# A local transformer stage: the first weight blocks fetched ahead of the small vectors, and one output projection moved in the odd passes

**Profile.** How to read it: one execution, slowest core, us unless ns; L and a number is a source line. 1 busy time by engine, 2 the same in 40 slices (tenths; PEclk the granted TensorE clock), 3 DMA queues, 4 the chain that set the end, 5 groups by cost and what they waited for, 6 DMA issues and landing times. The chain is left out here.

```text
span 1025.7 us, 22518 instructions; the slowest of 8 cores (1012.3 to 1025.7 us)
## 1 busy us (share of the span) xinstructions
PE 965.0 (94%) x9146; PEld 658.0 (64%) x9146; DVE 588.4 (57%) x1324; ACT 496.6 (48%) x1049; POOL 428.0 (42%) x404
## 2 busy tenths in 40 slices
PE   9998998989999999999998999999998999899898
PEld 5675664435646576776767676775867576657645
DVE  3253764674274767657575666747665657562632
ACT  2323222533355655546664565647654765463332
POOL 1530230209353847347480666528471855290000
PEclk8999989999999999999999999999999999999999
DMA  8204300004013142133312243121512262233000
GB/s 227 73 1 112 121 1 1 0 23 125 3 39 81 45 139 83 33 94 96 83 43 60 67 114 108 32 68 37 161 52 67 59 170 62 67 85 109 1 1 11
DMA packets 57874, 70.64 MB, mean 69 GB/s; under 512 B 19568, under 2 KB 39980, under 8 KB 57516
## 3 DMA queue, kind: packets, MB, share of 16 engines
q1 hardware_dynamic: 57772, 69.21, 24.6%
HBM read 58.28 MB, written 0.26 MB: 57 GB/s over the span
## 5 line engine op out<-in xcount | busy, mean ns | idle before, releaser
L44 PE MATMUL l2f_ps<-l2f_in_wqkv,l2f_xs 128*128 128x512 f32 x272 | 154.2, 567 | 0.5 <-DVE l2f_sin_part L2393 0.4
L2586 POOL TENSOR_TENSOR l2f_w_low<-l2f_in_weight_slots,l2f_w 128x512 bf16<-128x512 f32 (+4 forms) x84 | 67.3, 810 | 163.5 <-ACT l2f_w L2677 163.5
L2573 POOL TENSOR_TENSOR l2f_by_token<-l2f_by_token,l2f_sin_part 128x512 f32<-128x512 f32 x90 | 114.8, 1284 | 26.8 <-DVE l2f_sin_part L2393 26.8
L2586 POOL TENSOR_TENSOR l2f_in_wqkv_low<-l2f_in_weight_slots,l2f_in_wqkv 128x512 bf16<-128x512 f32 x60 | 76.3, 1286 | 90.8 <-ACT l2f_in_wqkv L2677 90.5
L45 PE MATMUL l2f_ps<-l2f_in_wqkv_low,l2f_xs 128*128 128x512 bf16 x272 | 106.4, 391 | 0.0
L46 PE MATMUL l2f_ps<-l2f_in_wqkv,l2f_xs_low 128*128 128x512 bf16 x272 | 105.9, 390 | 0.0
L45 PE MATMUL l2f_ps<-l2f_lows,l2f_w 128*128 128x256 bf16 (+10 forms) x374 | 100.2, 269 | 0.0
L2581 POOL TENSOR_TENSOR l2f_by_token<-l2f_by_token,l2f_rnorm 128x512 f32<-128x512 f32 x90 | 92.6, 1044 | 8.1 <-ACT l2f_rnorm L2635 6.9
L2241 PE MATMUL l2f_ps<-l2f_qT,l2f_wo 128*128 128x256 f32 (+1 forms) x384 | 87.1, 377 | 3.1 <-ACT l2f_qT L2672 2.1
L2389 DVE TENSOR_TENSOR l2f_by_token<-l2f_ps,l2f_in_rotary 128x512 f32<-128x512 f32 x90 | 61.8, 687 | 46.0 <-ACT l2f_qk_squares L2619 44.8
L44 PE MATMUL l2f_ps<-l2f_xn_high,l2f_w 128*128 128x256 f32 (+7 forms) x242 | 80.4, 351 | 0.4 <-DVE l2f_lows L2455 0.4
(11 more groups left out here) (492 smaller groups left out, 2234.5 us busy)
## 6 DMA issues: line engine op xcount, KB each, us to landing
l2f_in_weight_slots<-in_L_ffn_Wqkv SPq DMA_DIRECT2D x72, 256.0 KB, 3.4
l2f_v_by_window<-l2f_v_by_window SPq DMA_DIRECT2D x40, 260.0 KB, 4.0
l2f_in_weight_slots<-in_L_ffn_W SPq DMA_DIRECT2D x36, 256.0 KB, 2.9
l2f_wo<-in_L_ffn_Wo SPq DMA_DIRECT2D x6, 1024.0 KB, 5.4
l2f_in_rotary<-in_rotary SPq DMA_DIRECT2D x6, 512.0 KB, 4.8
l0f_in_w<-in_L_ffn_W SPq DMA_DIRECT2D x2, 1024.0 KB, 10.9
l1f_in_weights<-in_L_ffn_w SPq DMA_DIRECT2D x2, 1024.0 KB, 8.6
l0x_in_wq<-in_L_xattn_w_q SPq DMA_DIRECT2D x1, 1024.0 KB, 7.6
```

Source lines behind the costliest of these rows:

```text
L44: pe.matmul(out, weights[0].bitcast(F32R), moving[0].bitcast(F32R), start=start, stop=False)
L2573: pool.tensor_tensor(part, part, tsn[:, n % 2, :], ALU.add).then_inc(rope_ready.sem, 1)
L2586: pool.tensor_tensor(low, raw, w, ALU.subtract).then_inc(done.sem, 1)
```

**Timings so far.**

| What | Value |
|---|---|
| Median of three runs | 1028.24 us |
| The profiled execution: its own time | 1027.89 us |
| The profiled execution: span of its slowest core (core 7) | 1025.7 us |
| Spans of the eight cores | 1012.3 to 1025.7 us |
| Busy on core 7: PE, DVE, ACT, POOL | 965.0, 588.4, 496.6, 428.0 us |
| The local transformer on core 7, by its first and last output sum | 339.4 to 942.7 us |

**Computes.**

```python
for i in range(6):
    x = attn_layer(shift_tokens(x), Wqkv[i], q_scale[i], k_scale[i], Wo[i]) + x
    x = ffn_layer(shift_tokens(x), ln_g[i], ln_b[i], W1[i], b1[i], W2[i], b2[i]) + x

# attn_layer: q, k, v = split(x @ Wqkv), 16 heads of 64; q and k normalised, scaled and rotated;
#   each window of 64 tokens looks at itself and the window before; softmax; @ Wo
# ffn_layer: xn = layernorm(x) * g + bln; a, gate = split(xn @ W1 + b1)
#   return (a * gelu(gate)) @ W2 + b2          # 682 hidden columns each
```

**Change tried.** Two things change. First, the first four feed-forward blocks of a layer (as many as there are slots) are issued right behind `spread_v`, ahead of the wait for `x_done` and of the seven small vectors; each waits for its own slot only. The other ten follow the vectors as before. Second, in the list "odd" on PE `out.1` moves from its place ahead of `values.3` to behind `outturn.2`.

```diff
         "odd": (
...
-            "outturn.1 out.0 out.1 values.3 outturn.2 out.2 outturn.3 P.k0a P.k1a out.3 P.q0b P.q1b P.q1a mean P.q0a P.k0b turn.k1a "
+            "outturn.1 out.0 values.3 outturn.2 out.1 out.2 outturn.3 P.k0a P.k1a out.3 P.q0b P.q1b P.q1a mean P.q0a P.k0b turn.k1a "
...
                 spread_v(l * B)
+                for n, blk in enumerate(ffn_blocks[:SLOTS]):
+
+                    if l:
+                        sp.wait_ge(qkv_low.sem, qkv_low.at(l - 1, len(qkv_blocks) - SLOTS + n + 1))
+                    else:
+                        sp.wait_ge(qkv_split.sem, qkv_split.at(1))
+                    load_block(l, n, blk, ffn_in, ffn_split, l)
                 sp.wait_ge(x_done.sem, x_done.at(l * B))
...
-                if l:
-                    sp.wait_ge(qkv_low.sem, qkv_low.at(l))
-                else:
-                    sp.wait_ge(qkv_split.sem, qkv_split.at(1))
-                for n, blk in enumerate(ffn_blocks):
+                for n, blk in enumerate(ffn_blocks[SLOTS:], SLOTS):
                     if n == 6:
                         carry_v(l * B + LAST)
                     load_block(l, n, blk, ffn_in, ffn_split, l)
```

**After the run.** Change in run time: -1.3%.

The kernel after takes 1012.56 us in the median of six executions; the kernel before, measured beside it, 1026.51 us. The ratio is 0.9869 with a 95% interval of 0.9837 to 0.9901, a gain of 13.4 us (10.2 to 16.7). Two of the six took 1129.44 and 1122.32 us because the cores of one die ran at a much lower granted clock; the ratio leaves them out. The profiled execution took 1012.41 us, and the slowest core's span is 1010.3 us.

The account below looks back on a forecast made before the run. PE bounds the kernel, waiting through ACT for late feed-forward blocks. Core 7 gains 14.2 and 2.1 us, to 1009.4; core 4 gains 7.5, to 1011.6; the slowest near 1011 plus 2.2 us gives 1013 us, range 1007 to 1022.

Parts of the forecast that it names:

- The fetch on core 7: Even passes 2 to 10: blocks issued early end ACT's weight waits and PE's lower clock behind them, gaining 14.2 us.
- The residue of pass 8: At `values.3` of pass 8, PE still waits about 1.0 us, as ACT must still do `ocopy.1` and `exps.3`.
- The waits of up to 1 us: At `hf.4` in list "even", block 4 may land late; taken at 0, with 5 x 1 us kept for the range.
- the clock came back: Behind core 7's waits in passes 4, 6, 8 and 10, PE's lower clock goes: 1.7 us each, half in pass 10.
- The largest term: Pass 4 of core 7: early blocks gain 4.5 us, 2.7 us of PE's wait and 1.8 us of clock.
- The odd passes: Passes 1, 3 and 5: moved `out.1` covers the copy PE awaits at `out.2`, 0.7 us each, 2.1 us together.
- the 0.04 us of slack: At `values.3` in odd passes, `out.0` alone ends 0.04 us after `exps.3`, so no new wait was counted.
- The step that failed: Core 4 would gain 7.5 us, to 1011.6 us, and so put the slowest core near 1011 us.
- The clock that stays (1): Rival: PE's lower clock does not come back; core 7 gains only 10.2 us, time 1018 us; chance 0.17.
- The wait that moves to block 4 (2): Rival: PE waits as long at block 4; only the odd passes gain, 2.1 us, time 1026 us; chance 0.08.
- `values.3` (3): Rival: in odd passes `values.3` waits for all of `exps.3`, 3.3 us lost, time 1018 us; chance 0.05.
- POOL's subtractions (4): Rival: POOL's earlier subtractions hold DVE's division by the softmax sums, 24 us in five passes, time 1042 us; chance 0.04.

Follow-up runs that it names:

- the order on ACT: The kernel before, with the first roundings of weights put behind `exps.3` on ACT in passes 0, 2, 4, 6, 8 and 10; ratio 1.0079 to the kernel before.
- e_eight: The kernel after, with `exps.3` of pass 8 moved ahead of `hf.1` and `ocopy.1` on ACT; ratio 0.9893 to the kernel before.

**Why the prediction was right, and where it was not.**

The predicted 1013 us and the measured 1012.56 lie 0.4 us apart, but not all of the working behind the number held.

**The fetch on core 7: held, pass by pass.** Fronts of the profiled executions, core 7, before less after: pass 2, 19.85 - 18.82 = 1.0 us (predicted 1.0); pass 4, 4.5 (4.5); pass 6, 3.8 (4.0); pass 8, 2.5 (2.8); pass 10, 2.3 (1.9). Pass 0 lost 0.3 where I had 0. The sum of the six is 13.8 us, predicted 14.2. The residue of pass 8, predicted at 1.0 us, is 0.81:

```profile
773.34 0.74 PE L2214 MATMUL l2f_ps<-l2f_v_by_window,l2f_sin_part 128*64 128x65 f32 x16 [0.81 <-ACT l2f_sin_part L2664]
```

The waits of up to 1 us that I had held possible at block 4 in the list "even" did not come: on core 7 one wait of ACT for feed-forward blocks is left, 0.8 us at `hf.6` of pass 8, and the longest on any core, 1.4 us, lengthened no front of passes 2 to 8. On core 7 the clock came back, also in pass 10, where I had counted half. One reading in the working was off: by the earlier trace rows the blocks lie ready at about 545.4 us (540.76, four issues of 0.4 us, 2.9 us to landing), some 12 us before 556.94 and not 15; nothing hung on it.

**What I took for the kernel was this execution.** The largest term, 4.5 us in pass 4, is not in the second trace of the kernel before at all. One trace showed me a wait; it could not show me that it hangs on SP issues that take 3.2 us at one time and 4.8 at another. In pass 4 a first block issued by 4.77 us behind `exact.0` cost nothing, one at 5.21 us cost 1.4 us and more. So steep a step is not SP's lateness alone, and here the mechanism of my term fell short. Block 1 (128 rows of 680 bytes) comes in 128 packets; the trace's packets show when they ended. Pass 4, eight cores, us behind `exact.0`:

```
trace              block 0 issued   120 of 128 ended   last 8 ended     instruction packet
before, first       5.21 to 5.91     7.77 to 8.66      9.09 to 10.26    began 6.82 to 7.68, ended 8.13 to 8.86
before, second      4.32 to 4.77     6.79 to 7.29      6.90 to 7.35     began 7.42 to 7.82
```

In the first trace the last eight packets, a sixteenth of them, came 0.65 to 1.98 us after the rest on every core, and a packet of 16384 bytes that brings instructions was under way while the block came in; on cores 0, 3, 4 and 6 the first of the eight began within 0.02 us of that packet's end. In the second trace that packet began when the block was there. On core 7 the difference is 1.98 us, so by my estimate from these rows some 2 of the 4.02 us of ACT's wait are this meeting of two transfers, which SP's lateness only brought about. That one of the 16 DMA engines carried both is argued from the sixteenth; the packets do not name an engine. Elsewhere lateness alone was enough: in pass 2 of the second trace a block issued at 4.70 us, with no such lag of the last eight, cost 0.8 us, as SP then took 1.6 us for that issue. Fetched early, the blocks escape both.

**The odd passes: right mechanism, too small.** Each of the three gained 0.95 us on every core (19.73 to 18.78), 2.85 us in all, where I had 0.7 and 2.1 from the idle time at `out.2`. The other 0.25 us a pass stand in no row of waits; ends of matmuls are modelled, so an idle time read between two of them is only near the truth. `values.3` did not wait for `exps.3`, as the 0.04 us of slack said.

**The step that failed: which core is slowest, and by how much.** I had core 4 gain 7.5 us and set the time by it, at 1011.6 us of span. It came to 1002.4 us, and core 5, second slowest before at 1023.2 us, I had not looked at. Core 4's even fronts gave 106.25 - 99.19 = 7.1 us (I had 5.4) and its odd ones 2.8, so 9.9; the remaining 6.8 us of the 16.7 are not of the change: its `exact.0` of pass 0 began 4.5 us earlier, and passes 7, 9 and 11 were 1.8 us shorter. Core 7 likewise began 4.6 us earlier. Such starts change without any change of the kernel: in the first trace of the kernel before cores 4, 5 and 7 began at 316.6 to 316.9 us and the others at 309.2 to 312.2, in the second core 0 was last at 316.9 and core 7 began at 309.9. The time was set by core 3, which began early too, but spent 59.3 us in passes 7, 9 and 11, where the other seven needed 53.6 to 55.6, and 2.6 us more than they in pass 10. Its rows in pass 9, and the windows behind them and in pass 10:

```profile
811.32 0.38 PE L2182 MATMUL l2f_ps<-l2f_qT,l2f_kT 64*64 64x128 f32 x6
813.36 1.03 PE L2182 MATMUL l2f_ps<-l2f_qT,l2f_kT 64*64 64x128 f32 x34 [1.66 <-issue]
814.32 0.39 PE L2194 MATMUL l2f_ps<-l2f_max_by_head,l2f_minus_one_of_head 4*128 4x256 bf16 x4
815.45 2.02 PE L2214 MATMUL l2f_ps<-l2f_v_by_window,l2f_qk_squares 128*64 128x65 f32 x32 [0.74 <-ACT l2f_qk_squares L2664]
...
815.30:818.30 3.00, 2.85 (x38) 2.25 (x42) 1.22 (x4) 1.74 (x5) 1.64 (x2) 0.50 0.51 138
...
866.60:873.20 6.60, 6.06 (x87) 4.82 (x80) 1.42 (x6) 3.16 (x11) 1.92 (x3) 0.50 0.09 15
```

PE stops in the middle of a group of matmuls, for nothing that a row of another engine shows, runs on at half clock, and meets the lower clock again in pass 10. Without its excess over the other cores, some 7 us, core 3 would stand near 1003 us, and core 5 with 1006.6 would be the slowest. So the gain was larger than I had for most cores, and a term that my sum did not hold took it back; that both came to 1013 us is partly luck.

**The rivals.** The clock that stays (1): not so, on core 7 all four stretches went. The wait that moves to block 4 (2): no, though the order on ACT showed that it does move there when the first blocks are rounded late. `values.3` (3): no wait. POOL's subtractions (4): they do come beside other work of DVE, but what they lengthen is the instruction behind `xs`, and the division not at all. DVE and POOL in pass 4 of core 3, and the same DVE line with POOL at rest in pass 3:

```profile
554.74 0.49 DVE L2352 TENSOR_SCALAR l2f_xs<-x 128x256 fp32r<-128x256 f32 x2
555.27 1.72 DVE L2374 TENSOR_TENSOR l2f_xs_low<-x,l2f_xs 128x256 bf16<-128x256 f32 x2
...
550.56 0.43 DVE L2419 TENSOR_TENSOR l2f_by_token<-l2f_ps,l2f_recip 128x256 f32<-128x256 f32 x1
...
550.24 1.78 POOL L2589 TENSOR_TENSOR l2f_w_low<-l2f_in_weight_slots,l2f_w 128x512 bf16<-128x512 f32 x2 [21.03 <-ACT l2f_w L2680]
...
555.04 1.67 POOL L2589 TENSOR_TENSOR l2f_w_low<-l2f_in_weight_slots,l2f_w 128x512 bf16<-128x512 f32 x2 [0.22 <-ACT l2f_w L2680]
...
493.63 0.76 DVE L2374 TENSOR_TENSOR l2f_xs_low<-x,l2f_xs 128x256 bf16<-128x256 f32 x2
```

`xs_low` takes 1.72 us instead of 0.76, `xs` its 0.49, and the division that PE waits for, with POOL at work from 550.24 to 552.02, the 0.42 to 0.43 that it takes without. The Trainium skill, "SBUF — State Buffer", section "Who interferes with whom", has it so: two inputs in SBUF contend with a GpSimd instruction that reads there, and one does not, outside the two-port modes; the trace agrees, with 1.72 for `xs_low` and 0.43 for the division.

**A small price that I had not seen.** Pass 0's front is 18.88 to 19.27 us in the mean in all five traces with blocks fetched ahead of `x_done`, and 18.81 to 18.85 in the six others of the table. The rows name "issue" at `values.0` (0.52 us on core 5 of the kernel after).

**What to carry to other kernels.**

When an engine waits for a DMA, ask what the issuing queue did just before: here seven tiny transfers of 0.35 us and more each, issued behind a wait, held back four large ones, and a few more of them cost 17 us. Look at the packets too: in pass 4 a sixteenth of a block made it late. Issue first what is needed first, even if its issue slot looks free enough, for the length of an issue varies from run to run. And where the time is that of the slowest of eight cores, take a wait's size from all cores and from more than one trace; the one core that is slowest is partly so by chance, and the next slowest may be so for a reason of its own.

**What the runs showed of the hardware that I had not expected.**

**An issue on SP has no fixed length.** The same DMA of the same bytes at the same place took 0.35 us or some 1 us more, and a block now and then 2.2 us; the seven vectors of pass 4 took from 3.15 to 4.79 us. In one trace all eight cores were long at that place, in another all short. Packets that bring instructions on the trace's queue q14 do not explain it: in the first trace of the kernel before, 92 of the 135 issues that took 0.5 us or more above the median of their line (300 to 950 us, all cores) ended over 10 us behind the last such packet. The cause stays open.

**Most of PE's "issue" waits stand behind a packet of instructions.** The trace lists, beside the data, 73 packets of 16384 bytes a core on a queue of kind instruction (q8). Held against PE's waits in the traces of the kernels (us from the span's start):

```
kernel, core       line    PE goes on   waited   packet ended   from its end
after 3            L2182      813.36      1.66         812.09           1.27
after 3            L2182      914.52      1.19         912.99           1.53
after 5            L2214      318.92      0.52         317.48           1.44
after 5            L2182      816.49      1.43         815.19           1.30
after 2            L2182      713.24      1.31         711.91           1.33
e_eight 3          L2182      817.21      2.21         815.64           1.57
before 7           L2179      833.02      1.31         831.63           1.39
```

PE goes on 1.3 to 1.6 us after such a packet ends. It meets this mostly in `exact`, with its many short matmuls (34 in 1.03 us in the row at 813.36). The 1.0 us put down to "issue" in pass 10 before is of another kind: the last such packet had ended 7.3 us earlier, which fits the late `exps.2` that the prediction named. The Trainium skill, "Runtime: NRT & Kernel Launch", section "Instruction fetch mechanics", says that engines stream their instructions in blocks of 16 KiB by DMA while they run, and that crossing a block is mostly hidden; the packet size agrees, and hidden it was not here, by up to 2.2 us in these rows. In pass 9 of the kernel after the packet was not slow on core 3 (0.92 us) but began late, 1.85 us behind `exact.0`, and 0.09 us on core 0, which did not wait. Why it begins late on some cores and not on others was not tried. The early blocks of pass 0 may hold it back, as the price in pass 0 suggests; that is argued, not shown.
